# A tile's combination on VectorE in the experts stage: one piece after the hidden product, or two pieces at the ends of turns

### Which function is being tuned?

```python
logits = xf @ Wr.T + expert_bias
rw = jax.nn.softmax(logits, axis=-1)
topw, topi = jax.lax.top_k(rw, TOP_K)
topw = jax.nn.softmax(topw, axis=-1)
combine = jnp.sum(jax.nn.one_hot(topi, NUM_EXPERTS, dtype=xf.dtype) * topw[..., None], axis=1)
shared = _swiglu(xf, sW1, sW2, sW3)
h = jax.nn.silu(jnp.einsum('td,efd->etf', xf, eW1)) * jnp.einsum('td,efd->etf', xf, eW3)
eo = jnp.einsum('etf,edf->etd', h, eW2)
specialist = jnp.einsum('te,etd->td', combine, eo)
moe_out = (shared + specialist).reshape(B, S, d)
return X + moe_out
...
x = x + gb * _L0_ffn_ref(h, ...)
```

### What does the change do?

The function combine(t) becomes two: weigh(t), the two weighted sums with the waits for the gathered rows and the shared result, and close(t), the gate and the residual. Both are called at the end of VectorE's turn, behind the remainder of the hidden transposes and the addition of the shared result. For tiles 0 to 15 weigh(t) comes at turn 60 + 2t and close(t) at turn 61 + 2t; for tiles 16 to 31 both come in the turn in which the combination was.

```diff
-        COMBINE = {SPARSE1 + 5 + 2 * t: t for t in range(NT)}
-        COMBINE.update({SHARED1 + 4 + t: NT + t for t in range(NT)})
+        WEIGH = {SPARSE1 + 4 + 2 * t: t for t in range(NT)}
+        WEIGH.update({SHARED1 + 4 + t: NT + t for t in range(NT)})
+        CLOSE = {SPARSE1 + 5 + 2 * t: t for t in range(NT)}
+        CLOSE.update({SHARED1 + 4 + t: NT + t for t in range(NT)})
...
-            def combine(t):
-
-                h, r = t // NT, t % GR
-                if t == 0:
-                    dve.wait_ge(L["row"], 16)
+            def weigh(t):
+
+                r = t % GR
                 dve.wait_ge(s_back[r], 32 * (t // GR + 1))
                 dve.wait_ge(S["yd"], t + 1)
                 for k in range(2):
                     v.scalar_tensor_tensor(out=x2[:, t, :], in0=back[:, r, k, :], scalar=top[3 - k][:, t:t + 1], in1=x2[:, t, :],
                                            op0=ALU.mult, op1=ALU.add).then_inc(S["done"], 1)
                     dve.wait_ge(S["done"], 4 * t + k + 1)
+
+            def close(t):
+
+                h = t // NT
+                if t == 0:
+                    dve.wait_ge(L["row"], 16)
                 v.tensor_tensor(x2[:, t, :], x2[:, t, :], bc[:, 0, h, :], ALU.mult).then_inc(S["done"], 1)
                 dve.wait_ge(S["done"], 4 * t + 3)
                 dve.wait_ge(s_res[t % OR], 16 * (t // OR + 1))
...
                 if n < ITEMS:
                     hidden(n)
-                if n in COMBINE:
-                    combine(COMBINE[n])
                 if 1 <= n <= ITEMS:
                     h_lo(n - 1)
                 if 2 <= n <= ITEMS + 1 and tile_of(n - 2) is not None:
                     add_shared(n - 2)
+                if n in WEIGH:
+                    weigh(WEIGH[n])
+                if n in CLOSE:
+                    close(CLOSE[n])
```

### What does the profiler show before the change?

How to read it: one execution, slowest core, us unless ns; L and a number is a source line. 1 busy time by engine, 2 the same in 40 slices (tenths; PEclk the granted TensorE clock), 3 DMA queues, 4 the chain that set the end, 5 groups by cost and what they waited for, 6 DMA issues and landing times. The chain is left out here.

```text
span 2332.0 us, 48690 instructions
## 1 busy us (share of the span) xinstructions
PE 2047.4 (88%) x13983; PEld 1778.9 (76%) x13983; DVE 1668.4 (72%) x4189; ACT 1464.0 (63%) x3617; POOL 871.5 (37%) x1569
## 2 busy tenths in 40 slices
PE   2899999999889899379999999899999968699997
PEld 1677777777777788368989888688888867588776
DVE  3567677767676776478888886688888857444668
ACT  2576676666667666248888885587888843245442
POOL 2243424333342433005544542155454523550505
PEclk7899999999999999699999999999999975899999
DMA  3100000000000000430000000000000012153625
GB/s 121 28 15 15 24 14 24 23 17 20 19 19 19 23 6 19 172 126 1 0 0 0 0 0 0 1 1 0 0 0 0 0 61 68 73 167 111 195 93 161
DMA packets 66377, 95.42 MB, mean 41 GB/s; under 512 B 7472, under 2 KB 56496, under 8 KB 66096
## 3 DMA queue, kind: packets, MB, share of 16 engines
q1 hardware_dynamic: 60080, 76.97, 10.3%
q0 software_dynamic: 6144, 16.79, 2.2%
HBM read 51.00 MB, written 38.54 MB: 38 GB/s over the span
## 5 line engine op out<-in xcount | busy, mean ns | idle before, releaser
L398 POOL TENSOR_SCALAR wa_prob<-wa_prob,wa_rinv 128x192 f32<-128x192 f32 x512 | 243.4, 491 | 545.9 <-DVE wa_rinv L567 545.8
L1098 ACT CAST la_pThi<-la_b_t 128x512 fp32r<-128x512 f32 x512 | 293.0, 588 | 139.7 <-PE la_b_t L1414 131.7
L1169 DVE TENSOR_TENSOR la_pTlo<-la_b_t,la_pThi 128x512 fp32r<-128x512 f32 x520 | 346.7, 684 | 44.4 <-ACT la_pThi L1098 41.9
L1037 POOL TENSOR_SCALAR la_prob<-la_prob,la_rinv,la_level 128x1024 f32<-128x1024 f32 x256 | 305.8, 1205 | 76.7 <-DVE la_rinv L1280 76.7
L1271 DVE TENSOR_REDUCE la_nmax<-la_b_s 128x1 f32<-128x1024 f32 x256 | 311.2, 1216 | 21.8 <-PE la_b_s L1403 21.7
L1414 PE MATMUL la_b_t<-la_ident,la_prob 128*128 128x128 f32 x2048 | 304.6, 277 | 11.6 <-DVE la_pTlo L1169 5.3
L1111 ACT ACTIVATE la_prob<-la_b_s,la_nmax 128x1024 f32<-128x1024 f32 x256 | 288.4, 1127 | 7.3 <-DVE la_nmax L1271 5.3
L1414 PEld LDWEIGHTS la_b_t<-la_ident,la_prob 128*128 128x128 f32 x2048 | 236.0, 141 | 63.0 <-DVE la_pTlo L1169 35.8
L1423 PE MATMUL la_b_o<-la_pThi,la_v_st 128*128 128x256 f32 x1024 | 271.1, 298 | 0.0
L1423 PE MATMUL la_b_o<-la_pTlo,la_v_st 128*128 128x256 f32 x1024 | 255.3, 282 | 0.0
L1403 PE MATMUL la_b_s<-la_khi,la_q_now 128*128 128x512 f32 x512 | 219.5, 429 | 13.9 <-ACT la_prob L1111 13.9
(11 more groups left out here) (318 smaller groups left out, 5420.2 us busy)
## 6 DMA issues: line engine op xcount, KB each, us to landing
x_sorted<-la_zeros SPq DMA_DIRECT2D x10, 1024.0 KB, 10.8
ex_arena<-x_sorted SPq DMA_DIRECT2D x80, 128.0 KB, 2.3
y_sorted<-ex_arena SPq DMA_DIRECT2D x80, 128.0 KB, 1.7
ex_arena<-in_experts SPq DMA_DIRECT2D x9, 768.0 KB, 4.2
wa_xa<-in_x SPq DMA_DIRECT2D x8, 512.0 KB, 5.2
wa_v_st<-wa_v_st SPq DMA_DIRECT2D x16, 256.0 KB, 3.0
wa_xr<-in_x SPq DMA_DIRECT2D x8, 512.0 KB, 3.9
x_scratch<-wa_xr SPq DMA_DIRECT2D x8, 512.0 KB, 2.7
```

What stands on the lines that cost most here:

```text
L398: x = nc.gpsimd.tensor_scalar(p, p, rinv[:, r, hd:hd + 1], 1.0, ALU.mult, ALU.mult)
L1037: nc.gpsimd.tensor_scalar(p, p, rinv[:, h:h + 1], level[:, h, j:j + 1], ALU.mult, ALU.mult).then_inc(S["pn"], 1)
L1098: nc.scalar.copy(pT[0][:, 4 * j:4 * j + 4, h % 2, :], b_t[j % 2][:].rearrange("p (k n) -> p k n", k=4)).then_inc(S["thi"], 1)
L1169: return nc.vector.tensor_tensor(out, psum, hi.bitcast(F32), ALU.subtract)
```

### How long did it take before?

| what | value |
|---|---|
| timed executions | 2331.2, 2331.79, 2334.47 us; median 2331.79 |
| span of the profiled execution | 2332.0 us |
| busy TensorE | 2047.4 us (88%) |
| busy VectorE | 1668.4 us (72%) |
| busy ScalarE | 1464.0 us (63%) |
| busy GpSimd | 871.5 us (37%) |

### What did the forecast say?

TensorE was taken to set a turn without a combination, at 2.56 us. From 2331.8 us, about 16.5 us of the 18.4 us lost would come back: 2331.8 - 16.5 = 2315.3 us, range 2311.5 to 2322.

### Faster or slower?

Faster: a run takes 0.7% less time than it did.

The changed kernel takes 2317.66 us (median; 2315.12 to 2318.21) where the kernel before took 2333.13 us (median of its four executions beside it): a ratio of 0.993, 95% interval 0.9918 to 0.9943. The time lies in the forecast range and 2.4 us above the forecast; 1.3 us of that is the forecast's starting point, 2331.8 us, the median of three executions. The profiled executions span 2332.0 and 2316.3 us, 15.7 us apart.

The account below looks back on a forecast made before the run.

Parts of the forecast that it names:

- 18.4 us: Stretch with sixteen combinations, 2164.66 to 2267.55: 33 turns take 102.89 us where 84.5 would do, 18.4 us lost.
- about 16.5 us back: Gain expected in the 33 turns with the first sixteen combinations: most of the 18.4 us lost, about 16.5.
- one step, remainder late, so down projection late: Combination ahead of the hidden transposes' remainder starts it at 2166.83 instead of about 2165.00; TensorE's down projection follows on the chain.
- the two parts, 1.03 and 0.80 us: VectorE's 1.83 us split over two turns: with about 1.0 us of other operations, about 2.05 of 2.56 us needed.
- The x remainder was to be some 0.6 us late: On VectorE, the x remainder comes some 0.6 us late, but TensorE wants it only for the next turn.
- The case for slower: Parts ahead of the x remainder delay TensorE 1.83 us a tile against 1.15: 0.68 us lost each, about 2343 us; slower 0.03.
- The first weighted sums: At the first combination: they come some 2.1 us earlier and may wait for their gather, once, by at most that.
- The last sixteen combinations: Weighing and closing share a turn there, VectorE busy 44.06 of the last 49.09 us: no gain, only the order changes.

### Why was the prediction right, and what it did not see?

**The lost time and its place.** The prediction took the 33 turns around the first sixteen combinations to lose 18.4 us against 33 turns at 2.56 us, because the combination stood ahead of the remainder of the hidden transposes, and expected about 16.5 us back. The 33 turns fell from 102.89 to 85.71 us: 17.18 us. That is the whole of the gain, for the time after them changed by 0.10 us; between the medians it was 15.5 us. The 1.9 us that the prediction held back of 18.4 it took from no row; what stayed lost is told under what is left. The main cause is that VectorE's 1.83 us block no longer stands ahead of that remainder: with the whole combination moved behind it, unsplit, the 33 turns took 88.88 us, so the order alone gives 14.0 of the 17.2 us.

**How the delay became lost time.** The prediction had one step, remainder late, so down projection late. The runs showed two, of 0.65 and 0.41 us a tile: TensorE's down projection started that much later behind the hidden transposes, and its gate and up projection that much later behind the transposes of x. In the changed kernel the remainder starts 1.73 us ahead of the down projection that uses it (2179.29 to 2181.02), and 0.56 us pass between the two starts when the projection has to wait, as in the kernel before from 2166.83 to 2167.39; so it may be 1.17 us late. The old block made it 1.83 us late: 0.66 over, and the down projection started 0.65 us late. With the weighted sums and the gate alone left ahead of it, 1.37 us of work, the down projection started 0.20 us late. The second step is TensorE's reading of the next expert's number from SBUF, a 307 ns load and register work behind it. TensorE's sequencer, which takes the engine's instructions in, does that ahead of need as long as it is not held: in the changed kernel the load starts 1.4 us before the projection. When the down projection was held for the remainder, the reading came late too, and the gate and up projection waited another 0.41 us for it. With only that reading moved behind the projection, and the combination left where it was, this second loss vanished and the 33 turns fell from 102.89 to 94.85 us. The sum was right without this because it took the loss as a whole from turns with and without a combination.

The Trainium skill ("TensorE: Matmul & The Clock Gate", section "Architectural detail: the array is 16× 32×32, not 1× 128×128") gives TensorE's engine queue a depth of 64 instructions. The traces agree that instructions are taken in well ahead: in the changed kernel the load starts 1.4 us before the projection that it stands ahead of. How deep the queue is, no run here shows.

**The split.** The prediction argued from the two parts, 1.03 and 0.80 us, fitting into two turns. They fit, but the split is the lesser half of the change. Unsplit at the end of its turn the combination costs 0.09 us a tile more, where the x remainder comes just late (5.18 us for two turns against 5.09). Split but left ahead of the remainder, the 33 turns took 90.82 us; the down projection was on time, and the loss from the late reading was there. With the reading moved as well two turns took 5.09 us where nothing disturbed them, as in the changed kernel. So either part of the change removes most of the loss, and their gains, 14.0 and 12.1 us, do not add up, because they remove the same waits.

**The bounds that held.** The x remainder was to be some 0.6 us late without harm: it starts at 2165.39, behind the weighted sums, and VectorE still waits 0.43 us before the next product. The case for slower, that TensorE would pay the parts in every turn, is refuted by that same idle time. The first weighted sums might have waited up to 2.1 us for their gather: they start at 2164.36 with no idle time. The last sixteen combinations were to gain nothing: the rest of the span took 64.45 us before and 64.35 after.

**What is left.** At 5.09 us for two turns 33 turns would take 84.0 us; they took 85.71. The difference lies in two pairs of turns, of 5.54 and 6.42 us, and most of it is the late reading again, behind another wait. SyncE issues loads and stores in order, and its next residual load waits until the store of an output tile has landed; the load of a sorted block stands behind it. Its queue at that place in the changed kernel:

```profile
2193.30 0.47 SPq L1599 DMA_DIRECT2D out_x<-ex_arena  x1
2196.76 0.33 SPq L1595 DMA_DIRECT2D ex_arena<-x_scratch  x1
2197.14 0.43 SPq L1586 DMA_DIRECT2D ex_arena<-x_sorted  x1
```

From 2193.77 to 2196.76, 3.0 us, nothing is issued. The block's load, issued at 2197.14, lands 3.2 us later; TensorE waits 0.2 us for it. The transposes of x start at 2200.39, and so does the reading, whose load takes 573 ns this time. The chain of waits, and the load:

```profile
2200.39 0.44 PE ex_b_x L1934 x2
2200.83 0.68 issue
2201.51 1.66 PE ex_b_gu L1986 x6
```

```profile
L1971 PEldq TENSOR_LOAD <-ex_table x1: 573/573/573, 2200.4 to 2200.4; - x1
```

The gate and up projection starts 1.12 us after the transposes instead of 0.14. In the two turns before it starts 0.56 and 0.22 us after them, with the reading's load 0.86 us ahead of it instead of 1.4; what held the sequencer there no row names. These three make 1.5 of the 1.8 us that the two pairs lost. ScalarE also waits 1.8 us in all for stores of block results, and did not before, but the chain through these turns runs over TensorE and the reading, and not over ScalarE. The faster turns move the same bytes in less time (176 GB/s against 147), and the median landing of the block results' stores went from 2.1 to 2.8 us. That SyncE's blocked queue makes the load late is read from the order of these rows; the changed kernel with the reading moved, or with the residual load elsewhere, was not tried.

### What carries over to other kernels?

On an engine that runs in order, put work that nobody waits for behind the operation that another engine waits for, and size the slack from starts: how far ahead of its use an operation starts where nothing is late, less the latency from it to its use. A wait costs more than its length where the waiting engine's sequencer has other slow work behind it, such as reading a register from SBUF; move that work away from the instruction that is waited for. The work that the change leaves in place can be exposed again by another wait, here by that for a load. Look for such a second gap by comparing start-to-start distances with an undisturbed turn, since the profile names no releaser for it.

### What did the runs show of the hardware?

TensorE's sequencer can be held, and lose time, while the array shows no wait: with the remainder 1.03 us late the down projection came on time (0.13 to 0.14 us behind the transposes), and yet the gate and up projection after it started 0.3 to 0.7 us late, for a load of 296 to 720 ns from SBUF into a register and 151 ns of register work behind it.
